# Two gated attention and expert layers: a merged launch, a barrier moved, outputs gathered by groups

### What is the reference?

```python
x = x + tanh(g_xattn[0]) * attention_0(layernorm(x), ctx, ctx, ...)   # 16 heads of 8, with biases
x = x + tanh(g_ffn[0])   * experts_0(layernorm(x), ...)               # a shared expert, and the best 2 of 8
x = x + tanh(g_xattn[1]) * attention_1(layernorm(x), ctx, ctx, ...)   # 16 heads of 64, causal
x = x + tanh(g_ffn[1])   * experts_1(layernorm(x), ...)               # of the best 2 of 8, the one of higher index

def attention(q, k, v, Wq, Wk, Wv, Wo, bo):      # per batch and head
    p = softmax(masked((q @ Wq) @ (k @ Wk).T * scale))
    return concat_heads(p @ (v @ Wv)) @ Wo + bo

def experts_0(x, ...):
    gates = top2(softmax(x @ router_w))
    return shared(x) + sum(gates[e] * (gelu(x @ up[e]) @ down[e]) for e in chosen) + x
```

### What does the change do?

The launch phase is gone: its loads are issued in the first attention, from two queues, with x in four quarters, and statistics are taken by quarter. In the first experts' phase the second batch of keys and values is interleaved with the router's work; 10 batches come before the tiles, 2 behind them, and 2 in the second attention ahead of its first transpose. The phase ends after the load of the first quarter of the experts' outputs is issued; the other loads, the sums, the statistics and the deviations move into the second attention, by quarters, the last two quarters inside its first steps. Keys and values have four buffers there, of which two serve as the staging buffers before; each batch of them comes back in one transfer. Its loops are written out.

The diff, cut to its core:

```diff
-KV_FIRST, KV_SECOND = 2, 8
-KV_ORDER = list(range(2, B)) + [0, 1]
+KV_FIRST, KV_SECOND = 2, 10
+KVB = 4
+KV_LATE = B - 2
+KV_ORDER = list(range(KVB, B)) + list(range(KVB))
...
-def start_phase(nc, k, w):
...
# first attention, SyncE
+            sp.dma_start(k.x[:, 0:GB, :], w['xr'][:, 0:GB, :]).then_inc(x_in[0], 16)
+            sp.dma_start(k.wk0[:, :], w['wk0']).then_inc(keys_in, 16)
...
+            for g in range(1, GROUPS):
+                sp.dma_start(k.x[:, GB * g:GB * g + GB, :], w['xr'][:, GB * g:GB * g + GB, :]).then_inc(x_in[g], 16)
...
# first attention, ScalarE
+            act.dma_start(ctxT[0][:, :], w['ctxT'][0]).then_inc(ctx_in[0], 16)
...
+            act.wait_ge(gates_in, 32)
+            nc.scalar.activation(k.tg[:, :], k.graw[:, :], ACT.Tanh).then_inc(tanh_done, 1)
...
# first attention, GpSimd
+            invert_std(nc, k, rstd_ready, range(1))
...
             mask_k(0, 0, 0)
             mask_k(0, 1, 0)
+            pool.wait_ge(var_ready, 2)
+            invert_std(nc, k, rstd_ready, range(1, GROUPS))
+            pool.wait_ge(bo_full, 1)
...
             for g in range(GROUPS):
+                pool.wait_ge(x_in[g], 16)
                 add_base(g)
                 if g < U - 1:
                     normalize(0, 0, 0, g)
...
# first attention, VectorE
             for g in range(U):
                 find_low(0, 0, 0, g)
                 if g:
                     invert(0, 0, 0, g - 1)
+            dve.wait_ge(outputs_in, 16 * 2)
+            dve.wait_ge(bv_made, 1)
+            nc.vector.tensor_tensor(bo[:, :], y_ps[:, 0, :], bo[:, :], ALU.add).then_inc(bo_full, 1)
...
+def load_outputs(sp, k, g):
+    for p in range(2):
+        src = k.outs[0][p * B + GB * g:p * B + GB * g + GB].rearrange("b s d -> s b d")
+        sp.dma_start(k.z[:, p, GB * g:GB * g + GB, :], src).then_inc(k.z_in[g], 16)
...
# second attention, SyncE
+            for g in range(1, GROUPS):
+                load_outputs(sp, k, g)
-            for b in range(2, B):
-                q, n = b % 2, KV_ORDER.index(b)
+            for b in range(KVB, B):
+                q, n = b % KVB, KV_ORDER.index(b)
                 sp.wait_ge(k.kv_stored[n % 2], 16 * (n // 2 + 1))
-                sp.wait_ge(sc_made, 2 * (b - 2) + 2)
-                sp.dma_start(kT[q][:, :, :].rearrange("p c s -> p (c s)"), k.kv[b][:, 0:INNER]).then_inc(k_in[q], 16)
-                sp.wait_ge(o_made, 2 * (b - 2) + 2)
-                sp.dma_start(v[q][:, :], k.kv[b][:, INNER:]).then_inc(v_in[q], 16)
+                sp.wait_ge(o_made, 2 * (b - KVB) + 2)
+                sp.dma_start(k.kv_sb[q][:, :], k.kv[b]).then_inc(kv_in[q], 16)
...
# second attention, TensorE
+            for n in range(KV_LATE, B):
+                for part in range(4):
+                    late_keys_values(n, part)
+            turn_x(0, in_ps)
+            turn_x(1, t_ps)
+            project_q(0, 0, o_ps)
...
# second attention, GpSimd
+            sum_outputs(0)
+            deviations(0)
+            sum_outputs(1)
...
+            add_base(0)
+            deviations(1)
+            sum_outputs(2)
+            sum_outputs(3)
             for g in range(U):
-                shift(0, 0, g)
+                shift(0, g)
...
# second attention, GpSimd, in step(b)
+                if b < 2:
+                    deviations(b + 2)
+                    add_base(b + 2)
...
# second attention, VectorE, in step(b)
+                if b < 2:
+                    gather(b + 2)
+                elif b < 4:
+                    centres(b)
...
# first experts, SyncE, at the end
-                for g in range(GROUPS):
-                    for p in range(PICKS):
-                        src = out_dram[p * B + GB * g:p * B + GB * g + GB].rearrange("b s d -> s b d")
-                        sp.dma_start(z[:, p, GB * g:GB * g + GB, :], src).then_inc(z_in[g], 16)
+                load_outputs(sp, k, 0)
# first experts, TensorE
+                for part in range(4):
+                    keys_values(0, part)
+                for g in range(GROUPS):
+                    turn_group(g)
+                    keys_values(1, g)
...
             if first:
                 pe.wait_ge(hT_ready, NT)
-                keys_values(KV_FIRST + KV_SECOND, B)
+                for n in range(KV_FIRST + KV_SECOND, KV_LATE):
+                    for part in range(4):
+                        keys_values(n, part)
```

More of the change, by code:

```diff
@@ L126, in norm_stats, with invert_std @@
                                    op0=ALU.mult, op1=ALU.add).then_inc(ready, 1)
-def invert_std(nc, k, ready):
-    for g in range(GROUPS):
+def invert_std(nc, k, ready, groups=range(GROUPS)):
+    for g in groups:
         own = slice(GB * g, GB * g + GB)
@@ L314, in pair @@
                             project_k(i, par, 2)
[L315 to L318, removed]
+            pe.wait_ge(keys_in, 16 * 4)
             for par in range(2):
[L320 to L324, removed]
+                pe.wait_ge(ctx_in[par], 16)
+                nc.tensor.matmul(first_k[par], wk[:, :], ctxT[par][:, :], start=True, stop=True).then_inc(k_made, 1)
+            for par in range(2):
+                pe.wait_ge(xn_ready, par + 1)
+                nc.tensor.transpose(first_x[par], xn[par][:, :], k.ident[:, :]).then_inc(xnT_made, 1)
+            pe.wait_ge(queries_in, 16 * 2)
+            for par in range(2):
+                pe.wait_ge(xnT_ready, par + 1)
+                pe.wait_ge(kraw_ready, par + 1)
+                nc.tensor.matmul(first_q[par], wq[:, :], xnT[par][:, :], start=True, stop=True).then_inc(q_made, 1)
+            nc.tensor.matmul(y_ps[:, 0, :], ctxT[0][:, :], wv[:, :], start=True, stop=True).then_inc(v_made, 1)
             for g in range(U):
@@ L400, in _ @@
             for par in range(2):
[L401 to L405, removed]
+                act.wait_ge(q_made, par + 1)
+                for u in range(U):
+                    r = 32 * u
+                    last = nc.scalar.activation(qT[par][r:r + 32, u, :], first_q[par][r:r + 32, :], ACT.Identity,
+                                                bias=bq[r:r + 32, :], scale=-scale)
+                last.then_inc(q_ready, 1)
+            take_v(0, 0, 0, 0)
             for g in range(U):
@@ L558, in _ @@
                 norm(0, par, 0)
-            dve.wait_ge(rstd_ready, GROUPS)
+            for g in range(1, GROUPS):
+                dve.wait_ge(x_in[g], 16)
+                for b in range(GB * g, GB * g + GB):
+                    nc.vector.bn_stats(k.stats[:, b, :], k.x[:, b, :]).then_inc(row_own, 1)
+            dve.wait_ge(row_own, B)
+            norm_stats(nc, dve, k, norm_own, var_ready, slice(GB, B), 6)
             for g in range(U):
@@ L662, in _, with late_keys_values, turn_x, project_q @@
         def _(pe):
-            def turn_x(b, q):
-                pe.wait_ge(xn_ready, b + 1)
[L665 to L671, removed]
+            def late_keys_values(n, part):
+                bank, keys = first_kv_banks[part], k.ctxT[:, KV_ORDER[n], :]
+                m = 4 * (n - KV_LATE) + part
+                if m >= 4:
+                    pe.wait_ge(kv_ready, m - 3)
+                if part < 2:
+                    for c in range(G):
+                        at = 128 * (G * part + c)
+                        mm = nc.tensor.matmul(bank[:, c, :], k.wk1[:, at:at + 128], keys, start=True, stop=True)
+                else:
+                    at = 512 * (part - 2)
+                    mm = nc.tensor.matmul(flat(bank), keys, k.wv1[:, at:at + 512], start=True, stop=True)
+                mm.then_inc(kv_made, 1)
+            def turn_x(b, bank=in_ps):
+                pe.wait_ge(xn_ready, b + 1)
+                if b >= 2:
+                    pe.wait_ge(q_ready, 2 * b)
+                nc.tensor.transpose(bank[:, 0, :], xn[b % 2][:, :], k.ident[:, :]).then_inc(xnT_made, 1)
+            def project_q(b, half, bank=in_ps):
+                pe.wait_ge(xnT_ready, b + 1)
+                if b >= 2 and half:
                     pe.wait_ge(q_ready, 2 * b + 1)
@@ L744, in _ @@
-            pe.wait_ge(k.att1_in, 16 * W1)
-            pe.wait_ge(k.kv_taken, 4 * B)
-            for b in range(2):
-                pe.wait_ge(xn_ready, b + 1)
-                nc.tensor.transpose((t_ps if b else in_ps)[:, 0, :], xn[b][:, :], k.ident[:, :]).then_inc(xnT_made, 1)
-            pe.wait_ge(xnT_ready, 1)
-            for n, bank in enumerate([o_ps, y_ps, in_ps, t_ps]):
-                b, half = divmod(n, 2)
-                if n == 2:
-                    pe.wait_ge(xnT_ready, 2)
-                for c in range(G):
-                    at = 128 * (G * half + c)
-                    mm = nc.tensor.matmul(bank[:, c, :], k.wq1[:, at:at + 128], xnT[b][:, :], start=True, stop=True)
-                mm.then_inc(q_made, 1)
-                if n:
-                    scores(0, 0, 0, n - 1) if n < 3 else scores(0, 1, 1, 0)
@@ L760, in _, with step @@
-            rounds(step, pe)
-            values(PAIRS - 1, B - 1, 1, 1)
```

(177 more changed lines are left out.)

416 lines of the change are left out of this document (182 added, 234 removed).

### What does the profiler show before the change?

One profiled execution on the slowest core, in us unless ns is written; L12 is line 12 of the kernel. 1 busy time (PEld: TensorE's weight loads), 2 busy tenths in 40 slices (PEclk: granted clock), 3 DMA queues, 4 the chain that ended last, 5 costly groups with the idle time before them and its releaser, 6 DMA issues. The chain is left out here.

```text
span 653.0 us, 15107 instructions
## 1 busy us (share of the span) xinstructions
PE 544.1 (83%) x4514; PEld 439.4 (67%) x4515; DVE 362.9 (56%) x926; ACT 364.9 (56%) x1138; POOL 357.2 (55%) x361
## 2 busy tenths in 40 slices
PE   1799999997999979999984599999999975205995
PEld 0366666665768759999853478788889865204995
DVE  4387777775373003344231678788888954600553
ACT  1799999992642644343442467666676752302663
POOL 3666666663237713445432698777777852170444
PEclk9999999998899989999986899999999996555998
DMA  3011111164401971222190034545423130022231
GB/s 97 5 58 58 56 56 56 56 202 147 170 13 55 346 267 47 66 66 73 62 362 1 33 114 147 194 134 204 146 96 127 66 123 10 8 105 82 81 97 41
DMA packets 36364, 67.35 MB, mean 103 GB/s; under 512 B 7520, under 2 KB 22880, under 8 KB 34112
## 3 DMA queue, kind: packets, MB, share of 16 engines
q1 hardware_dynamic: 30528, 43.81, 21.6%
q10 hardware_dynamic: 2016, 14.68, 5.7%
q0 software_dynamic: 3776, 8.31, 3.6%
HBM read 43.80 MB, written 28.60 MB: 111 GB/s over the span
## 5 line engine op out<-in xcount | busy, mean ns | idle before, releaser
L439 POOL TENSOR_TENSOR att_probs<-att_probs,att_inv 128x512 f32<-128x512 f32 x64 | 66.5, 1040 | 47.5 <-DVE att_inv L502 47.4
L380 ACT ACTIVATE att_probs<-att_sc_ps,att_low 128x128 f32<-128x128 f32 x256 | 89.9, 382 | 1.6 <-DVE att_low L482 1.2
L855 POOL TENSOR_TENSOR att_probs<-att_probs,att_low 128x512 f32<-128x512 f32 x64 | 66.6, 1040 | 27.5 <-DVE att_low L892 26.0
L1332 POOL DMA_INDIRECT slots<-ffn_rowbuf,ffn_slot x48 | 48.9, 1019 | 55.9 <-ACT ffn_rowbuf L1266 21.3
L860 POOL TENSOR_TENSOR att_probs<-att_probs,att_inv 128x512 f32<-128x512 f32 x64 | 66.5, 1040 | 15.5 <-DVE att_inv L898 15.4
L1198 PE MATMUL ffn_bank<-ffn_xt,ffn_upw 128*128 128x128 f32 x496 | 71.4, 290 | 1.6 <-ACT ffn_xt L1281 1.5
L259 PE MATMUL att_sc_ps<-att_kT,att_qT 128*128 128x512 f32 x128 | 70.4, 638 | 0.6 <-issue 0.6
L1281 ACT ACTIVATE ffn_xt<-ffn_bank 128x128 f32<-128x128 f32 x62 | 17.2, 277 | 92.8 <-PE ffn_bank L1186 92.6
L1208 PE MATMUL ffn_bank<-kept_wdn,ffn_hT 128*128 x496 | 67.3, 279 | 0.5 <-issue 0.3
L1198 PEld LDWEIGHTS ffn_bank<-ffn_xt,ffn_upw 128*128 128x128 f32 x496 | 64.3, 203 | 4.2 <-ACT ffn_xt L1281 2.8
L1340 POOL DMA_INDIRECT outs<-ffn_y,ffn_xin x39 | 37.5, 962 | 53.8 <-DVE ffn_y L1473 51.1
(11 more groups left out here) (178 smaller groups left out, 1183.8 us busy)
## 6 DMA issues: line engine op xcount, KB each, us to landing
kv<-ffn_stage ACTq DMA_DIRECT2D x14, 1024.0 KB, 4.7
kept_kT<-kv SPq DMA_DIRECT2D x14, 512.0 KB, 5.5
kept_v<-kv SPq DMA_DIRECT2D x14, 512.0 KB, 4.3
kept_wup<-in_up SPq DMA_DIRECT2D x16, 256.0 KB, 4.1
kept_wdn<-in_down SPq DMA_DIRECT2D x16, 256.0 KB, 4.7
ffn_xin<-slots SPq DMA_DIRECT2D x23, 128.5 KB, 2.2
ffn_xin<-slots SPq DMA_DIRECT2D x39, 65.0 KB, 2.0
slots<-in_padding SPq DMA_DIRECT2D x8, 260.0 KB, 4.0
```

The costliest lines, as they stand in the source:

```text
L380: last = nc.scalar.activation(p[:, hh, :], src[:, hh, :], ACT.Exp, bias=low[U * q + g][:, hh:hh + 1], scale=-1.0, accum_out=total[U * q + ...
L439: nc.gpsimd.tensor_tensor(p, p, wide(inv[U * q + g][:, :], S), ALU.mult).then_inc(probs_ready, 1)
L855: nc.gpsimd.tensor_tensor(p, p, wide(low[U * q + g][:, :], S), ALU.subtract).then_inc(shifted, 1)
L1332: nc.gpsimd.indirect_dma_start(slots_dram.rearrange("t s c -> (t s) c"), bass.IndirectOffsetOnAxis(slot[p][:, b:b + 1], 0), rowbuf[p][:, b ...
```

### How fast was the old version?

| what | value |
|---|---|
| median of 3 runs | 652.26 us (648.5 to 656.92) |
| profiled execution | 654.83 us |
| its span in the profile | 653.0 us |
| TensorE matmul, weight load busy | 544.1 us (83%), 439.4 us (67%) |
| VectorE, ScalarE, GpSimd busy | 362.9, 364.9, 357.2 us |
| mean granted TensorE clock | 0.921 of full |

### Did it help?

The edit saved 3.5% of the run time.

| | before | after |
|---|---|---|
| median | 654.28 us (648.5 to 656.92, 4 runs) | 630.51 us (630.16 to 630.99, 4 runs) |
| ratio | | 0.9649 (95% interval 0.9577 to 0.972) |
| profiled execution, its span | 654.83, 653.0 us | 630.23, 628.4 us |
| TensorE matmul busy | 544.1 us (83%) | 538.3 us (86%) |
| mean granted clock | 0.921 | 0.935 |

A forecast was written before the change was run, and what follows sets the result against it. TensorE was taken to bound the kernel except at two seams where it is nearly idle; 6 + 1 + 14 + 1 = 22 us, of which 20 were kept, gave 632 us, range 624 to 643.

The forecast's parts named there:

- The barrier near 332.5 us and the first transpose near 341.5, 13 us earlier: Seam to second attention: two key batches instead of the gathering precede the barrier, so its first transpose comes 13 us earlier.
- the 7 to 9 allowed: Behind the seam's barrier: two late key batches take TensorE 7 to 9 us, beside the first quarter's sum, statistics and power.
- One us more for a warmer clock at the seam: Seam to second attention: a warmer TensorE clock gives 1 us on top of the 13 us.
- Six us from the launch: Launch: no opening barrier, x in quarters, loads on two queues; first scores at about 12, gain 6 us, not 9.
- The limit named: Launch: full bias follows four minima on VectorE, then GpSimd's bias and 1.27 us base; first normalization at about 20.
- The tiles start 4 us later, for which 2.5 us were charged: First experts: ten key batches instead of eight delay the tiles some 4 us; loads landed and full clock, so 2.5 charged.
- The four buffers little, the written-out steps 1 us: Second attention: TensorE bounds it, busy 134.38 of 140 us; unrolled steps give about 1 us, four buffers little.
- Two us kept back for gathering in the first steps: Second attention's first steps: gathering and bases for later quarters fall there, so 20 us is kept of the 22.
- The way to not-faster: First steps: gathering delays VectorE and GpSimd, code fetched late; half the gain lost, 643 us; chances within 2% 0.20, slower 0.03.
- The router's 1 us: First experts: interleaving the second key batch with the router's work saves perhaps 1 us.

### Why was the prediction right?

The forecast was 632 us, in 624 to 643, and the kernel takes 630.51. The fall forecast was 20 us from a median of 652.26; with one more run of the kernel before its median is 654.28, and the fall is 23.8. The place of the gain and the two moves that made it, of the gathering and of the key batches, were named rightly; one link of the mechanism there was missed. That the sum came so near is in part luck: the launch was put 1 to 2 us too high and the clock 1 us, the seam 3.7 us too low, and the four buffers, put at little, turned out to be worth 4 us or more.

**Main cause.** Most of the gain was made at the seam between the first experts and the second attention. From the last tile's matmuls to the first transpose of the second attention it took 34.60 us before and 16.07 after; against these 18.5 us stand 1.8 paid at the tiles and 2.0 in the first step behind the seam. With the gathering of the experts' outputs (sums and row statistics) put back ahead of the barrier and the key batches put back behind the tiles, the kernel took 639.76 us, 9.3 more; with the gathering alone put back 639.64, and with the key batches alone put back 641.76. So neither part gives anything by itself. Two chains led to the barrier: the gathering, with the end of GpSimd's program, over at 348.3 us before the change, and the key batches, over at 346.4. Either one left there takes the gain: with the gathering put back the end of GpSimd's program opened the barrier at 333.5 us, with TensorE idle for 14.08 us; with the key batches put back their last copy ended at 333.5 us, and the gathering only began behind it, with TensorE idle for 8.55 us. After the change the gathering has left GpSimd's program, two key batches run beside its end, and the barrier opens at 323.0. With the launch alone put back the kernel took 4.0 us more, and with the lead of the four buffers taken away 5.7; added to the 9.3 that makes 19.0 of the 23.8, and the rest is covered by no run.

**What the prediction missed there.** It explained the late start of the second attention (348.60 us) by loads, sums, keys and four powers. The traces show one link more: GpSimd's program in that phase ends in a drain, an instruction of 7.3 us that begins with its last operation, the last sum at 341.0, and its end at 348.3 opened the barrier; ScalarE's last copy was over at 346.4:

```profile
345.78 0.60 ACT L1242 ACTIVATE kept_v<-ffn_bank 128x512 f32<-128x512 f32 x1 [0.26 <-PE ffn_bank L1117]
```

After the change the last operation is the last store of tile outputs, the drain runs from 315.5 to 322.7 beside the two key batches, which end at 322.2, and the barrier opens at 323.0. One small GpSimd operation added behind those batches moved it to 329.3 us and cost 4.9 us.

**The barrier near 332.5 us and the first transpose near 341.5, 13 us earlier.** On the time axis before (the 7.35 us won ahead of the seam added back) they came at 330.35 and 337.96, the latter 16.7 us earlier, so the term was 3.7 us too small: the barrier opened 2.2 us sooner than forecast, and the first transpose followed it by 7.6 us instead of 9. The two late key batches took 7.25 us (323.00 to 330.25), the low end of the 7 to 9 allowed.

**One us more for a warmer clock at the seam.** This step failed. The granted clock was higher (0.92 against 0.86 in the 14 us from the first transpose), but from there to the first transposed probabilities it took 13.58 us against 13.44 before: ScalarE copied the last batch's four parts before the transposed rows, and TensorE waited 1.78 us for it.

**Six us from the launch.** With the launch alone put back the kernel took 634.54 us, 4.0 more, loosely measured, and its trace ends the first attention 4.8 us later than the kernel after, so 6 was 1 to 2 us too much. The limit named, the full bias behind the minima on GpSimd's path, was right: the first scores came at 11.21 us (12 forecast), the first normalization at 21.04 (20 forecast).

**The tiles start 4 us later, for which 2.5 us were charged.** With ten key batches ahead of them instead of eight they started 4.9 us later behind the first scatter and took 3.1 less, so the cost was 1.8. Before, TensorE idled 2.84 us until the first tile's load and was granted 0.53 of its clock in the next 4 us; after, it idled 0.69 us and kept 1.00. By the Trainium skill, "TensorE: Matmul & The Clock Gate", section "What's actually happening", the array's clock goes between 1.2 and 2.4 GHz by what the engine did before; the trace agrees, with these numbers. The windows (us; busy time of PE, PEld, DVE, ACT, POOL; clock; DMA share; GB/s) of the kernel before, then of the kernel after:

```profile
239.00:243.00 4.00, 3.25 (x13) 2.68 (x14) 0.00 (x0) 0.55 (x2) 0.00 (x0) 0.53 0.89 262
```

```profile
236.50:240.50 4.00, 2.86 (x19) 2.20 (x19) 0.00 (x0) 0.88 (x4) 0.00 (x0) 1.00 0.86 351
```

**The four buffers little, the written-out steps 1 us.** This step failed in its split. A busy share of 134.38 in 140 us was read as no room, but the stretch ran from 395 us on and the waits were spread thinly over it: outputs stood up to 11.65 us apart while the second experts' weights were loaded between the batches' keys, and 10.24 to 10.27 later. With the buffers' lead taken away and the steps left written out the kernel took 636.18 us, 5.7 more; by the traces, the intervals in the kernel before exceed 10.26 us by 4.1 us in all. The written-out steps gave nothing that shows: late looped batches before stand as far apart as written-out ones after (10.25 to 10.27).

**Two us kept back for gathering in the first steps.** Right in kind, 1 us too small: from the first transposed probabilities to the third output it took 46.71 us with the gathering by quarters and 43.75 with it whole, ahead of the barrier. The way to not-faster, in which this and late code give back half the gain, did not come: it was 3.0 us, and the written-out steps behind it stand 10.25 to 10.27 us apart.

**The router's 1 us** stays open in size. The traces say 1.7 (28.72 to 27.06 us), but kernels with the same code there took 24.5 to 27.1 us for this stretch, all less than before, and it was not tried alone.

### What carries over to other kernels?

Where several chains end at one barrier close together, as here within 2 us, shortening one gives little: list the last event of every engine, the drain of its program included, and move all that end late, or leave the barrier's tail to an engine with work of its own. What more buffers are worth does not show in a busy share of 96%, but in the distance of like events from step to step: where it varies, look for what else the same queue loads. And give an engine that starts a phase something to do while the first data is gathered, so that neither its time nor its clock is lost: with the gathering ahead of the barrier TensorE idled for 14.08 us and then took 3.76 us for 16 matmuls at a granted clock of 0.50, where it takes 2.02 us at 1.00 behind 1.45 us of idling.

### What was not expected of the hardware?

GpSimd's drain at a phase's end was 7.2 to 7.4 us in the first experts, 4.4 us in the second experts, and 1.1 us in the attentions, where GpSimd issues no indirect transfers; it was 6.0 us behind a memset of 0.10 us, more than 6 us after the last indirect transfer was issued. The first experts' program has 71 such transfers and the second experts' 39, so the length may go with their number (about 0.1 us each, an estimate from these two); that was not tried.

By the Trainium skill, "Runtime: NRT & Kernel Launch", section "Instruction fetch mechanics", taken branches can cost an instruction fetch, and kernels prefer full unrolling where possible. No such cost is shown here: looped and written-out batches both take 10.24 to 10.27 us.
